# Causal mask added by VectorE in the pass that takes the score maxima

**Trace summary.** The page is one execution under the profiler, slowest core; times in us unless marked ns, Lnnn a source line. Parts: engine busy times, 40 slices in busy tenths (PEclk is TensorE's granted clock), DMA queues, the critical chain, the costliest instruction groups (busy, mean ns, idle before and its releaser), DMA issues. The chain is left out here.

```text
span 2212.3 us, 37830 instructions
## 1 busy us (share of the span) xinstructions
PE 1578.1 (71%) x9274; PEld 1034.9 (47%) x9275; DVE 1384.3 (63%) x4509; ACT 800.7 (36%) x1710; POOL 678.7 (31%) x903
## 2 busy tenths in 40 slices
PE   5979999579999907756565656565654358999990
PEld 4855555446676603433333333333332145766660
DVE  2534444444444451699999999999999533444445
ACT  1114443111111103557575757475755321111110
POOL 1321111013332221343535353545443402223321
PEclk9989999689999956878878778787765578999995
DMA  7400000310000024000000000000020051111103
GB/s 262 143 5 11 10 9 5 115 41 33 32 32 33 28 89 149 5 1 6 1 6 0 6 0 6 0 6 1 6 115 1 1 195 43 33 33 33 33 26 116
DMA packets 57858, 92.52 MB, mean 42 GB/s; under 512 B 5968, under 2 KB 47760, under 8 KB 57232
## 3 DMA queue, kind: packets, MB, share of 16 engines
q1 hardware_dynamic: 36592, 57.50, 7.4%
q0 software_dynamic: 7488, 20.46, 2.9%
q10 hardware_dynamic: 13664, 13.38, 2.0%
HBM read 74.81 MB, written 16.52 MB: 41 GB/s over the span
## 5 line engine op out<-in xcount | busy, mean ns | idle before, releaser
L1423 PE MATMUL c_t<-ident,c_prob 128*128 128x128 f32 x512 | 113.2, 360 | 328.8 <-POOL c_prob L1234 328.8
L1902 DVE MATCH_REPLACE8 w_up<-c_top,w_up 128x256 f32<-128x256 f32 x768 | 308.4, 409 | 0.2 <-issue 0.2
L1234 POOL TENSOR_TENSOR c_prob<-w_up,c_prob 128x512 f32<-128x512 f32 x128 | 162.4, 1269 | 430.4 <-ACT c_prob L1773 430.4
L2373 ACT ACTIVATE e_hid<-e_raw 128x512 f32<-128x512 f32 x156 | 98.2, 630 | 530.0 <-DVE e_raw L2403 530.0
L1898 DVE MAX8 c_top<-w_up 128x8 f32<-128x256 f32 x768 | 286.8, 414 | 2.6 <-DVE c_top L1898 1.9
L2323 PE MATMUL e_u<-w_up,e_xgT 128*128 x624 | 285.6, 601 | 1.9 <-DVE e_xgT L2383 1.4
L2344 PE MATMUL e_yb<-w_down,e_hidT 128*128 x1248 | 282.5, 379 | 1.1 <-DVE e_hidT L2391 1.1
L1423 PEld LDWEIGHTS c_t<-ident,c_prob 128*128 128x128 f32 x512 | 72.7, 178 | 372.2 <-POOL c_prob L1234 315.2
L2344 PEld LDWEIGHTS e_yb<-w_down,e_hidT 128*128 128x128 f32 x1248 | 231.2, 190 | 30.7 <-issue 2.5
L2403 DVE TENSOR_TENSOR e_raw<-e_u,r_bias_up 128x512 f32<-128x512 f32 x156 | 107.9, 691 | 147.4 <-PE e_u L2323 147.4
L1773 ACT ACTIVATE c_prob<-w_up,c_neg_max 128x256 f32<-128x256 f32 x256 | 115.9, 500 | 218.7 <-DVE w_up L1902 218.6
(11 more groups left out here) (312 smaller groups left out, 2808.4 us busy)
## 6 DMA issues: line engine op xcount, KB each, us to landing
w_up<-in_L_up SPq DMA_DIRECT2D x16, 1024.0 KB, 14.2
w_down<-in_L_down SPq DMA_DIRECT2D x16, 1024.0 KB, 12.3
r_bias_up<-in_L_b_up SPq DMA_DIRECT2D x2, 4096.0 KB, 18.4
k_rows<-ys ACTq DMA_DIRECT2D x32, 256.0 KB, 2.8
c_cT<-in_ctxT SPq DMA_DIRECT2D x16, 256.0 KB, 2.7
x_rows<-x_all SPq DMA_DIRECT2D x2, 2048.0 KB, 8.5
x_all<-in_x ACTq DMA_DIRECT2D x1, 2048.0 KB, 13.4
e_bias_down<-in_L_b_down SPq DMA_DIRECT2D x2, 1024.0 KB, 4.6
```

What stands on the lines that cost most here:

```text
L1234: nc.gpsimd.tensor_tensor(prob[:, u % 2, :, :], kept[:, u % 2, :, :], prob[:, u % 2, :, :], ALU.subtract).then_inc(c_p_ready, 1)
L1423: last = nc.tensor.transpose(t_bank[:, c:c + P], prob[:, u % 2, h, kt * P:(kt + 1) * P], g.ident[:, :])
L1902: last = nc.vector.match_replace(rest[:, u % 2, h, :], top8[:, u % 2, h, r, :], src[h], NEG)
L2373: nc.scalar.activation(hid[:, c * 512:(c + 1) * 512], raw[:, c * 512:(c + 1) * 512], func)\
```

**Starting point.**

| what | value |
|---|---|
| median of 3 runs | 2208.41 us |
| profiled execution: own time / span | 2214.14 / 2212.3 us |
| PE busy | 1578.1 us, 71% of the span |
| PEld busy | 1034.9 us, 47% |
| DVE busy | 1384.3 us, 63% |
| ACT busy | 800.7 us, 36% |
| POOL busy | 678.7 us, 31% |
| 240 to 260 us: PE / DVE / ACT / POOL busy | 18.02 / 9.44 / 8.27 / 3.07 us |
| mask products L739 | 128, 161.8 to 377.9 us |
| maxima L948 | 128, 63.6 us busy |

**Reference program.**

```python
def _L0_xattn_ref(q, k, v, Wq, Wk, Wv, Wo):
    ...
    qh = _split_heads(q @ Wq.T)
    kh = _split_heads(k @ Wk.T)
    vh = _split_heads(v @ Wv.T)
    scores = jnp.einsum('bhqd,bhkd->bhqk', qh, kh) / np.sqrt(D_K).astype(np.float32)
    causal = jnp.tril(jnp.ones((S, S), dtype=bool))
    scores = jnp.where(causal, scores, -jnp.inf)
    attn = jax.nn.softmax(scores, axis=-1)
    out = jnp.einsum('bhqk,bhkd->bhqd', attn, vh)
    out = out.transpose(0, 2, 1, 3).reshape(B, S, D_MODEL)
    return out @ Wo.T
...
x = _layernorm(x + _L0_xattn_ref(x, ctx_1024, ctx_1024, ...), axis=-1)
```

**Modification.** VectorE gets a tile `mask` of 256 columns: the first 128 are zero, the last 128 hold the causal block. GpSimd fills it once at the start of the stage. For causal attention, one reduction over a pair of heads becomes two instructions, one per head: each adds the mask to the scores in PSUM, multiplies by -1, writes the result back in place, and takes its minimum, which is the negated maximum. A semaphore increment nobody waits for is put between the wait and the first of them. TensorE's mask products for these scores go, and each score product signals VectorE by itself. The mask products in `mirror` stay.

```diff
+    BIG = 3e38
...
+        mask = core.sb(f"{tag}_mask", [P, S])
+        carrier = core.sem(f"{tag}_carrier")
...
                 take(0)
+                nc.gpsimd.memset(mask[:, 0:P], 0.0).then_inc(filled, 1)
+                nc.gpsimd.tensor_copy(mask[:, P:S], g.causal16[:, 0, :]).then_inc(filled, 1)
                 nc.gpsimd.memset(pieces[:, :, :], 0.0).then_inc(filled, 1)
                 nc.gpsimd.memset(val[:, :, :], 1.0).then_inc(filled, 1)
-                pool.wait_ge(filled, 2)
+                pool.wait_ge(filled, 4)
...
                         last = nc.tensor.matmul(used[j][:, :, 0:seen], both[rows, m, 0, qt * P:(qt + 1) * P],
-                                                alone[rows, m, :, 1, 0:seen], start=True, stop=not causal)
-                        if not causal:
-                            last.then_inc(s_ps, 1)
-                    if causal:
-                        for j in range(PAIRS):
-                            nc.tensor.matmul(used[j][:, :, qt * P:(qt + 1) * P], g.ident16[:, :],
-                                             g.causal16[:, :, :], start=False, stop=True).then_inc(s_ps, 1)
+                                                alone[rows, m, :, 1, 0:seen], start=True, stop=True)
+                        last.then_inc(s_ps, 1)
...
-                    nc.vector.tensor_reduce(neg_max[:, m, qt:2 * QT:QT, j], src[:, :, 0:seen],
-                                            AX.X, ALU.max, negate=True).then_inc(max_ready, 1)
+                    if causal:
+                        dve.sem_inc(carrier, 1)
+                        for h in range(2):
+                            last = nc.vector.tensor_tensor_reduce(
+                                src[:, h, 0:seen], src[:, h, 0:seen], mask[:, S - seen:S], -1.0, BIG,
+                                ALU.add, ALU.min, neg_max[:, m, qt + QT * h, j:j + 1])
+                        last.then_inc(max_ready, 1)
+                    else:
+                        nc.vector.tensor_reduce(neg_max[:, m, qt:2 * QT:QT, j], src[:, :, 0:seen],
+                                                AX.X, ALU.max, negate=True).then_inc(max_ready, 1)
...
-                dve.wait_ge(filled, 2)
+                dve.wait_ge(filled, 4)
```

More of the change, by code:

```diff
@@ L821, in _ @@
                 project_qk(0, 0)
-                pe.wait_ge(filled, 2)
+                pe.wait_ge(filled, 4)
                 def body(i, age, last):
```

**Effect.** The kernel needs nearly the same time, 0.21% more.

The changed kernel took 2213.9 us (median of 20 runs, 2206.74 to 2215.77) against 2208.47 us for the kernel before (20 runs, 2203.43 to 2212.09): ratio 1.0021, 95% interval 1.0014 to 1.0028. It is slower by about 5 us. In a second comparison, in other rounds, the ratio was 1.0029 (1.0017 to 1.0040).

The account below looks back on a forecast made before the run. TensorE, busy 18 to 19 of every 20 us, was taken to be bound also by two waits for VectorE: 1.0 us growth against about 0.35 us gain, net about +0.6 us a batch, +5 us over eight: 2213 us, range 2204 to 2228.

Parts of the forecast that it names:

- The sum: Whole batch of 28.3 us: growth and savings at TensorE's waits for VectorE net about +0.6 us, +5 us over eight.
- within 0.2%: Outcome of the whole kernel's time staying within 0.2% of the kernel before; chance 0.30.
- slower: Outcome of the whole kernel taking longer than before, beyond 0.2%; chance 0.48.
- VectorE's price for a pair of heads: Two 0.42 us passes plus an estimated 0.13 us each for giving out the minimum: 1.0 to 1.1 us, against 0.62.
- The first maximum can start 0.66 us earlier: Wide maxima, second half of a batch: the first starts 0.66 us earlier, 0.73 us after the scores.
- The first place: Second half's scores, wide maxima, transposed-context copy, product needing it: 4.74 us becomes 5.75, 1.0 us more.
- The second place: Before the values' copy: 1.7 us VectorE growth nearly fits 1.27 us idle; two removed masks bring TensorE about 0.35 us.
- The small maxima: Small maxima of a batch: claimed to delay little; no size given.
- the masks' time is lost in the wait for the context: At the transposed-context copy, VectorE's longer maxima swallow the removed masks' TensorE time, about 0.55 us a set.

**Why the prediction came out right, and for how much of it by luck.**

The prediction was 2213 us, slightly slower; measured were 2213.9 us. The direction was right, and so was the place where TensorE would wait longer. The sum was not: it had +0.6 us a batch through the waits, and the trace shows +0.07 us a batch at full clock. What fills the gap is a term that it didn't have, the granted clock, and that both come to about 5 us is luck. The kind of outcome was close too: the prediction set the border between "within 0.2%" and "slower" at a ratio of 1.002, and the measured ratio is 1.0021 (1.0014 to 1.0028).

**The main cause.** VectorE's longer maxima delay the copy of the transposed context, and TensorE, which lost its mask products just there, now stands still for 1.14 to 1.26 us before the product that waits for that copy, in six of the eight batches; before the change it did not wait there in these. After three of the six waits, in each of two traces of the changed kernel, TensorE's granted clock falls from 1.00 to 0.50 for some three microseconds, and a batch with such a fall takes 29.8 to 29.9 us instead of 28.4 us. A fourth fall, early in the stage, comes after TensorE's wait for the pieces of the maxima that GpSimd makes, 2.22 us where it was 1.16 before, and that batch takes 1.76 us longer. From the first copy of the values, which comes once a batch, to the eighth, the changed kernel takes 6.57 us more than before, and 6.4 of them lie in the four batches with a fall. The change cost 5.4 us between the medians (ratio 1.0021), and 6.1 us in a second comparison (1.0029). The test of it: with eight useless products put into the wait for the context, the wait shrank to 0.20 us, the three falls after it went away (the early one, not filled, stayed), the same seven batches took 2.17 us more than before instead of 6.57, and the kernel came out at ratios of 1.0008 and 1.0000, beside 1.0021 and 1.0029 without the products. The page "TensorE: Matmul & The Clock Gate" of the Trainium skill, section "What's actually happening", says that "the default state is throttled, and activity releases the throttle". The traces agree: a fall follows on little work, and three of four went away with added work.

Point by point:

- *VectorE's price for a pair of heads, forecast at 1.0 to 1.1 us:* it is 0.76 us (four pairs, that is eight passes, in 3.02 us), where the old reduction took 0.62 us. The pass itself (0.46 us) and the short instruction that gives out the minimum (0.14 us) were guessed well one by one, but the read starts together with the next pass and is nearly free. That an operation which writes out its accumulator is two instructions is what the Trainium skill says, "VectorE: DVE Perf Modes", section "Two Vector instructions with no wait between them"; the trace shows both, 0.14 us for the read.
- *The first maximum can start 0.66 us earlier, 0.73 us after the scores begin:* wrong. It starts 1.32 us after the scores begin, and began 1.39 us after them before, so signalling each pair's scores by itself brought 0.07 us. The trace shows the eight score products as two sets of four, and the four of a set run side by side, the second set from 264.57 to 265.18 us; the first maximum starts at 265.36 us. The forecast reckoned as if the first pair were done well before the fourth.
- *The first place (scores, maxima, copy of the context, product), forecast 1.0 us longer:* 0.34 us longer, 5.08 against 4.74 us. The two errors above, 1.18 us too much for the maxima and 0.59 us too little before them, cancel in part.
- *The second place (from the wide scores, those over 256 keys, of a batch's first half of heads to the product after the copy of the values), forecast to bring 0.35 us:* it brought 0.72 us, 5.36 us (278.50 to 283.86) against 6.08 us (276.90 to 282.98). VectorE's growth fitted into its idle time of 1.27 us before that copy, with 0.13 us to spare.
- *The small maxima (over 128 keys) delay little:* the two stretches that hold them cost 0.45 us a batch (9.38 against 9.16 us and 8.58 against 8.35 us). Most of it is in the second computation of the scores, with keys on the partitions, whose eight wide products take 1.30 us instead of 1.14: by the code they need PSUM banks that these maxima free, and these are free later. With 0.34 - 0.72 + 0.45 the batch is 0.07 us longer at full clock.
- *That the masks' time is lost in the wait for the context:* right at that place, where two of the four sets of mask products went, about 1.0 us, and it still got longer. With the mask products left out and the old reduction kept, a batch took 1.06 us less than before, of about 2.0 us of products; with the products kept and the new maxima, it took 0.97 us more. At full clock the two halves of the change all but cancel.
- *The granted clock:* not forecast at all. The trace of before had it at 1.00 through the middle of the stage, and the prediction took that as given while it forecast a new wait of TensorE.

What stays open: why only three of six equally long waits were followed by a fall; why the clock also fell twice when the mask products were kept beside the new maxima, after waits for the context of 0.41 us, and not once after waits of 0.48 us with the old reduction and no mask products; and how much of the early fall, after the wait for GpSimd's pieces, is due to the change, as nothing was put into that wait. The wait for the context is what brought the repeated falls here; which other conditions let one through was not settled.

**What to carry to other kernels.**

When work moves from a busy TensorE to another engine, forecast where TensorE will stand still and not only how long the chain gets: here the chain was even, and the price was the clock that fell after the new wait. Count batches by a mark that comes once in each and put the granted clock beside them: two kinds of batch with the same work point to the clock, not to the change's own durations. To test it, put useless products into the wait; if the falls go and the kernel gets faster with more work, it was the clock.

**What the runs showed of the hardware that was not expected.**

- A stand-still of TensorE of about 1.2 us, followed 0.7 us later by one of about 1 us that the kernel before had as well, was followed by a fall of the granted clock to 0.50 in three of six batches, in each of two traces. With 0.20 to 0.28 us in place of the first, the clock stayed at 1.00 in all six, again in two traces.
- Eight extra products a batch, in six of eight batches, made the kernel faster: 2210.46 against 2214.19 us in the same rounds.
- Reading VectorE's accumulator takes 0.14 us but overlaps the next pass: passes over 256 columns of 0.46 us each start every 0.38 us, reads included.
